# RMS attention: values taken with fp32 exponentials in four column groups and turned back, stacks built by GpSimd, projections fused and by quarters

### What does this kernel compute?

```python
q = x @ Wq.T                      # x: layernorm of the residual, (16, 128, 256)
kv = concatenate([context @ Wk.T, context @ Wv.T]).reshape(b, m, 32, 8, 2)
k, v = kv[..., 0], kv[..., 1]
q, k = rmsnorm(q), rmsnorm(k)     # over the 8 channels of a head, eps 1e-6
attn = softmax(einsum('bhnd,bhmd->bhnm', q, k) * 8 ** -0.5)
out = einsum('bhnm,bhmd->bhnd', attn, v)
residual += tanh(gate) * out
```

### What does the change do?

Exponentials are written once, as fp32, without the lift. The values' product is turned round: the values of one head (fp32, padded to 32 columns) are the stationary operand and the fp32 exponentials the moving one, with four heads in four groups of 32 columns of TensorE, so that the output comes with channels on partitions. It is copied to SBUF, transposed back in fp32, and normalised from PSUM by half tiles. The stacks, with their scaling, and the staged values are written by GpSimd. Queries and keys are transposed into one PSUM tile in turn. The projections use one weight for keys and values together (512 columns) and three PSUM buffers; context is split by quarters during the projections, with the low part by GpSimd. The normalised input is transposed once in fp32 and split behind the transpose. The roots and reciprocals of the norms go by quarters in the same stretch, as do the first two stacks and the clearing of the next layer's rows. All loops over tiles are unrolled. The diff, cut to its core:

```diff
-                def exponentials(t, r):
-                    act.wait_ge(s_S, t * NR + r + 1 + 2 * NR)
-                    act.wait_ge(s_O, t * NR + r + 1)
-                    for out in (E[:, r, :, :, :], Ep[:, r, 0, :, :, :]):
-                        last = nc.scalar.activation(out, S[:, r % 2, :, :, :], ACT.Exp, bias=lift[:, 0:1], scale=float(HD) ** -0.5)
-                    last.then_inc(s_E, 1)
...
-                def low(t, r):
-
-                    dve.wait_ge(s_E, t * NR + r + 3)
-                    nc.vector.tensor_tensor(Ep[:, r, 1, :, :, :], E[:, r, :, :, :], Ep[:, r, 0, :, :, :],
-                                            ALU.subtract).then_inc(s_El, 1)
...
-                def values(t, par, r):
-                    if r == 0:
-                        pe.wait_ge(s_osum, t + 1)
-                    pe.wait_ge(s_El, t * NR + r + 1)
-                    for i in range(NG // 2):
-                        for jj in range(2):
-                            h = (r // 2 * (NG // 2) + i) * GH + r % 2 * 2 + jj
-                            out = O[:, h // 16, h % 16 * 2 * HE:(h % 16 + 1) * 2 * HE]
-
-                            nc.tensor.matmul(out, Ep[:, r, 0, jj, i, :], vx[:, t, h, :, :].rearrange("p a d -> p (a d)"),
-                                             start=True, stop=False, skip_group_check=True)
-                            last = nc.tensor.matmul(out[:, 0:HE], Ep[:, r, 1, jj, i, :], vx[:, t, h, 0, :],
-                                                    start=False, stop=True, skip_group_check=True)
...
@@ new: normalise, transpose, split by quarters
+        def low(p):
+            dve.wait_ge(self.s_hi, p + 1)
+            nc.vector.tensor_tensor(self.target(1, p), self.turned(p), self.target(0, p), ALU.subtract).then_inc(self.s_lo, 1)
...
+        def normalise(c):
+            act.wait_ge(self.s_shift, c + 1)
+            for t in range(c * self.Q, (c + 1) * self.Q):
+                nc.scalar.activation(sh.H[:, t, :], sh.X[:, t, :], ACT.Identity, bias=self.shift[:, t:t + 1],
+                                     scale=self.rstd[:, t:t + 1]).then_inc(self.s_norm, 1)
+
+        def high(p):
+            act.wait_ge(self.s_T, p + 1)
+            nc.scalar.activation(self.target(0, p), self.turned(p), ACT.Copy).then_inc(self.s_hi, 1)
...
+    def tensor(self, pe):
+        for p in range(self.PAIRS):
+            pe.wait_ge(self.s_norm, 2 * p + 2)
+            if p >= self.BANKS:
+                pe.wait_ge(self.s_lo, p - self.BANKS + 1)
+            for i in range(2):
+                for k in range(KT):
+                    last = self.nc.tensor.transpose(self.TP[:, p % self.BANKS, i, k, :], self.sh.H[:, p * 2 + i, k * P:(k + 1) * P],
+                                                    self.sh.ident[:, :])
+            last.then_inc(self.s_T, 1)
...
@@ rms_attention: stacks by GpSimd
+        def stacks(pool, t):
+
+            par = t % 2
+            x = qkv[:, t, 0:2, :, :].rearrange("p s h d -> p (s h) d")
+            nc.gpsimd.tensor_tensor(x, x, rs[:, t, :].unsqueeze(2).to_broadcast([P, 2 * NH, HD]), ALU.mult).then_inc(s_n, 1)
+            pool.wait_ge(s_n, t + 1)
+            for side, st, second in ((0, qs, 1), (1, ks, 2)):
+                for slot in (0, second):
+                    last = nc.gpsimd.tensor_copy(st[:, par, :, slot * HD:(slot + 1) * HD], qkv[:, t, side, :, :])
+            last.then_inc(s_hi, 1)
+            pool.wait_ge(s_hi, t + 1)
+            nc.gpsimd.tensor_tensor(qs[:, par, :, 2 * HD:3 * HD], qkv[:, t, 0, :, :], qs[:, par, :, 0:HD], ALU.subtract)
+            nc.gpsimd.tensor_tensor(ks[:, par, :, HD:2 * HD], qkv[:, t, 1, :, :], ks[:, par, :, 0:HD], ALU.subtract).then_inc(s_lo, 1)
+
+        def values_staged(t):
+            nc.gpsimd.tensor_copy(vx[:, t % 2, :, 0:HD], qkv[:, t, 2, :, :]).then_inc(s_vx, 1)
...
+                        nc.gpsimd.memset(nothing[:, :], 0.0).then_inc(s_zero, 1)
+                        nc.gpsimd.memset(eps6[:, :], 1e-6).then_inc(s_zero, 1)
+                        nc.gpsimd.memset(qs[:, :, :, :], 0.0).then_inc(s_zero, 1)
+                        nc.gpsimd.memset(ks[:, :, :, :], 0.0).then_inc(s_zero, 1)
+                        nc.gpsimd.memset(vx[:, :, :, :], 0.0).then_inc(s_zero, 1)
+                        pool.wait_ge(s_zero, 5)
+                        nc.gpsimd.memset(vx[:, :, :, HD:HD + 1], 1.0).then_inc(s_zero, 1)
...
@@ projections
+                    pe.wait_ge(s_wqd, 1)
+                    pe.wait_ge(s_wkvd, 1)
+                    for t in range(NB):
+                        at = slice(t * P, (t + 1) * P)
+                        for out, x, w, s_ev, done in ((Qp[:, t % RING, 0:D], sh.hT, wq, s_q, s_Q), (KV[:, t % RING, :], cT, wkv, s_kv, s_KV)):
+                            if x is cT and t % QT == 0:
+                                pe.wait_ge(s_cl, t // QT + 1)
+                            if t >= RING:
+                                pe.wait_ge(s_ev, t - RING + 1)
+                            i = 0
+                            for a, b in PRODUCTS:
+                                for k in range(KT):
+                                    last = nc.tensor.matmul(out, x[:, a, k, at], w[:, b, k, :], start=i == 0, stop=i == 5)
+                                    i += 1
+                            last.then_inc(done, 1)
...
+                    def high(c):
+                        act.wait_ge(s_fc[c], 16)
+                        nc.scalar.activation(cT[:, 0, :, context(c)], fc[:, :, context(c)], ACT.Copy).then_inc(s_ch, 1)
+
+                    act.wait_ge(s_fq, 16)
+                    nc.scalar.activation(wq[:, 0, :, :], fq[:, :, :], ACT.Copy).then_inc(s_wqh, 1)
+                    act.wait_ge(s_fkv, 16)
+                    nc.scalar.activation(wkv[:, 0, :, :], fkv[:, :, :], ACT.Copy).then_inc(s_wkvh, 1)
+                    act.wait_ge(s_zero, 2)
+                    high(0)
+                    for t in range(NB):
+                        if t % QT == 0 and t // QT + 1 < QUARTERS:
+                            high(t // QT + 1)
+                        act.wait_ge(s_KV, t + 1)
+                        nc.scalar.activation(qkv[:, t, 1:3, :, :].rearrange("p s h d -> p (s h d)"), KV[:, t % RING, :], ACT.Copy).then_inc(s_kv, 1)
+                        act.wait_ge(s_kv, t + 1)
+                        act.wait_ge(s_q, t + 1)
+                        if t >= 2:
+                            act.wait_ge(s_ss, t - 1)
+                        nc.scalar.activation(sq[:, t % 2, :], qkv[:, t, 0:2, :, :].rearrange("p s h d -> p (s h d)"), ACT.Square).then_inc(s_sq, 1)
+                        if t % QT == 1 and t > QT:
+                            c = t // QT - 1
+                            act.wait_ge(s_ss, (c + 1) * QT)
+                            nc.scalar.activation(root[:, c * QT:(c + 1) * QT, :], ss[:, c * QT:(c + 1) * QT, :], ACT.Sqrt, bias=eps6[:, 0:1],
+                                                 scale=1.0 / HD).then_inc(s_root, 1)
+                    act.wait_ge(s_ss, NB)
+                    nc.scalar.activation(root[:, NB - QT:NB, :], ss[:, NB - QT:NB, :], ACT.Sqrt, bias=eps6[:, 0:1],
+                                         scale=1.0 / HD).then_inc(s_root, 1)
...
+                    queries(0)
+                    for t in range(NB):
+                        if t + 1 < NB:
+                            queries(t + 1)
+                        dve.wait_ge(s_sq, t + 1)
+                        nc.vector.reduce_sum(ss[:, t, :], sq[:, t % 2, :].rearrange("p (g d) -> p g d", d=HD), axis=AXX).then_inc(s_ss, 1)
+                        if t % QT == 2 and t > QT:
+                            factors(t // QT - 1)
+                    factors(QUARTERS - 1)
+
+                @block.gpsimd
+                def _(pool):
+                    for c in range(QUARTERS):
+                        pool.wait_ge(s_ch, c + 1)
+                        nc.gpsimd.tensor_tensor(cT[:, 1, :, context(c)], fc[:, :, context(c)], cT[:, 0, :, context(c)], ALU.subtract).then_inc(s_cl, 1)
+                    pool.wait_ge(s_rs, 1)
+                    for t in range(2):
+                        stacks(pool, t)
+                        values_staged(t)
...
@@ loop over tiles
+                for t in range(2, NB):
+                    pool.wait_ge(s_TK, t - 1)
+                    stacks(pool, t)
+                    pool.wait_ge(s_O, 2 * (t - 1))
+                    values_staged(t)
...
+                def queries_turned(t):
                     pe.wait_ge(s_lo, t + 1)
+                    if t:
+                        pe.wait_ge(s_kT, t)
+                    turn(t, qs, s_TQ)
+
+                def keys_turned(t):
+                    pe.wait_ge(s_qT, t + 1)
+                    turn(t, ks, s_TK)
...
+                def values(t, half):
+                    if half == 0:
+                        pe.wait_ge(s_vx, t + 1)
+                    pe.wait_ge(s_E, t * NR + half * 2 + 2)
+                    if t:
```

(91 more changed lines are left out.)

### What did one profiled run look like?

How to read it: one execution, slowest core, us unless ns; L and a number is a source line. 1 busy time by engine, 2 the same in 40 slices (tenths; PEclk the granted TensorE clock), 3 DMA queues, 4 the chain that set the end, 5 groups by cost and what they waited for, 6 DMA issues and landing times. The chain is left out here.

```text
span 2783.9 us, 54739 instructions
## 1 busy us (share of the span) xinstructions
PE 2135.9 (77%) x17577; PEld 1222.3 (44%) x17577; DVE 2098.3 (75%) x3880; ACT 1575.5 (57%) x2813; POOL 786.8 (28%) x596
## 2 busy tenths in 40 slices
PE   4748999999755658999755888888888853488655
PEld 2335555656444544888433333333333322256423
DVE  6876655555658987333766999999999987678798
ACT  3435433333337965333325999999999961355422
POOL 5720000000020005001311777777777741111000
PEclk9869999999875559999866555555555556877666
DMA  6242222222211043222200554444445420000000
GB/s 187 80 195 70 63 71 64 68 67 66 78 52 36 0 174 126 51 69 61 92 6 9 91 92 91 92 92 92 92 92 92 91 54 33 31 1 0 30 8 23
DMA packets 376618, 193.58 MB, mean 70 GB/s; under 512 B 305483, under 2 KB 348747, under 8 KB 374219
## 3 DMA queue, kind: packets, MB, share of 16 engines
q1 hardware_dynamic: 373389, 183.16, 26.4%
q0 software_dynamic: 3072, 8.39, 1.0%
HBM read 95.25 MB, written 23.09 MB: 43 GB/s over the span
## 5 line engine op out<-in xcount | busy, mean ns | idle before, releaser
L2042 ACT ACTIVATE qa_e<-qa_S,qa_nb,qa_sq 128x512 uint8<-128x512 f32 (+1 forms) x805 | 708.8, 890 | 16.1 <-DVE qa_nb L2057 9.3
L2053 DVE TENSOR_REDUCE qa_mx<-qa_S 128x1 f32<-128x512 f32 x1024 | 637.1, 682 | 25.7 <-PE qa_S L2008 23.4
L2008 PE MATMUL qa_S<-qa_kT,qa_qb 128*128 128x512 f16 x1024 | 535.7, 611 | 114.5 <-ACT qa_e L2042 102.8
L1984 POOL CAST qa_pT<-qa_eT 128x2048 bf16<-128x2048 uint8 x256 | 483.4, 1891 | 210.3 <-DMA qa_eT<-qa_e 150.4
L2008 PEld LDWEIGHTS qa_S<-qa_kT,qa_qb 128*128 128x128 f16 x1024 | 89.7, 106 | 456.0 <-ACT qa_e L2042 440.7
L859 PE MATMUL moe_G<-hT,moe_W 128*128 (+1 forms) x792 | 193.7, 381 | 7.1 <-DVE moe_zero L827 7.1
L868 PE MATMUL moe_O<-moe_W,moe_ap 128*128 (+1 forms) x1584 | 194.5, 273 | 4.1 <-DVE moe_ap L823 4.1
L2017 PEld LDWEIGHTS qa_O<-qa_V,qa_pT 128*128 128x128 bf16 x4096 | 162.1, 107 | 74.7 <-issue 66.6
L799 ACT ACTIVATE moe_ap<-moe_a 128x512 f16<-128x512 f32 x132 | 83.1, 630 | 195.5 <-DVE moe_a L821 195.5
L859 PE MATMUL moe_U<-hT,moe_W 128*128 (+1 forms) x792 | 192.7, 379 | 0.0
L1051 POOL MEMSET rms_nothing<- 128x512 f16 x1 | 0.5, 524 | 665.2 <-POOLq L964 665.2
(11 more groups left out here) (434 smaller groups left out, 3914.7 us busy)
## 6 DMA issues: line engine op xcount, KB each, us to landing
moe_wb<-weights_T SPq DMA_DIRECT2D x264, 128.0 KB, 2.9
moe_W<-in_moe_w SPq DMA_DIRECT2D x40, 384.0 KB, 11.8
moe_W<-in_moe_w SPq DMA_DIRECT2D x11, 1152.0 KB, 17.2
moe_xs_rows<-rms_nothing SPq DMA_DIRECT2D x46, 128.0 KB, 1.9
moe_ys_rows<-moe_ys SPq DMA_DIRECT2D x23, 256.0 KB, 2.1
conv_rows<-conv_parts SPq DMA_DIRECT2D x16, 256.0 KB, 3.0
qa_eT<-qa_e SPq DMA_TRANSPOSE x256, 3.1
conv_qst<-conv_rows SPq DMA_DIRECT2D x96, 32.0 KB
```

Of the source, the lines that this page charges most:

```text
L1984: nc.gpsimd.tensor_copy(pT[:, u % RING, :, :].rearrange("p (b r) q -> p b r q", r=2), pairs).then_inc(s_cast, 1)
L2008: nc.tensor.matmul(S[:, bank(m), :], qb[:, g // 2, j, g % 2, :], kT[:, g, q * QW:(q + 1) * QW], start=True, stop=True).then_inc(s_S, 1)
L2042: nc.scalar.activation(e8[:, u % RING, q * QW:(q + n) * QW], S[:, b:b + n, :].rearrange("p b c -> p (b c)"), ACT.Exp, bias=nb[:, u % 2:u % ...
L2053: nc.vector.reduce_max(mx[:, i, q:q + 1], S[:, bank(m + q), :], axis=AXX).then_inc(s_mx, 1)
```

### What were the times without the change?

| | before |
|---|---|
| median of 3 runs | 2780.93 us (2776.45 to 2784.58) |
| profiled execution | 2785.62 us, span 2783.9 us |
| mean granted TensorE clock | 0.728 |
| busy in the span: TensorE / VectorE / ScalarE / GpSimd | 77% / 75% / 57% / 28% |
| the layer in the trace | first statistics at 743.40 us, last write of X ends at 1010.07 us (1009.59 + 0.48) |
| first to last write of X in its loop | 862.5 to 1009.6 us, 15 tiles apart |

### What did the forecast say?

The prediction took ScalarE to pace the loop before and TensorE's chain after, at 7.3 us a tile. Saving 45 us in the loop and 37 in front gave 2781 - 45 - 37 = 2699 us, range 2665 to 2748.

### Faster or slower?

Faster: a run takes 3.4% less time than it did.

| | before | after |
|---|---|---|
| median | 2782.76 us (4 runs) | 2689.23 us (4 runs, 2688.23 to 2692.15) |
| ratio | | 0.9662, 95% interval 0.9649 to 0.9675 |
| profiled execution | 2785.62 us, span 2783.9 | 2689.27 us, span 2687.5 |
| the layer, from the end of the layer ahead to its last write of X | 742.01 to 1010.07, 268.1 us | 739.09 to 911.74, 172.7 us |

The kernel is 93.5 us faster, and the changed layer alone is 95.4 us shorter. The layer falls into four parts: normalisation up to the first projection, projections up to the last sum of squares or reciprocal, set-up, and the loop from its first scores. The first fence is the kernel before, the second the kernel after; after the window and its length stand the busy times of PE, PEld, DVE, ACT and POOL, the granted clock, the DMA share and GB/s.

The account below looks back on a forecast made before the run.

Parts of the forecast that it names:

- ScalarE sets the pace of the loop: Loop over tiles, kernel before: ScalarE, busy 131.19 of 148 us, paces it; with the change it needs 5.5 us a tile.
- 10.0 us of ScalarE a tile: Loop, kernel before: 8 exponentials of 1.12 us and one 1.03 us copy of turned queries in each tile.
- About 6.3 us a tile at 2.4 GHz, 10 at 1.2 GHz; I take 7.3: Loop after: TensorE's chain at either clock; 7.3 us a tile taken, 117 us in place of about 162, 45 us saved.
- dense fp32 work: Loop after: TensorE's denser work should lift the granted clock from 0.50 part of the time.
- The price of the fp32 products: Loop after: 32 fp32 products on 32 columns a tile at 0.060 us each, from the convolution's 30.9/512; 1.9 us a tile.
- The transposes back: Loop after: eight fp32 transposes a tile at 0.19 us each, from the causal layer's 48.1/256; 1.5 us a tile.
- the wait for the turned keys: Loop after: TensorE waits about 1 us a tile, since keys now share one PSUM tile with the queries.
- the four sets of scores with the 16 f16 transposes: Loop after, TensorE's chain: scores and 16 f16 transposes take about 2 us a tile at the full clock.
- GpSimd's stacks stay under the chain: Loop after: GpSimd's stacks, an estimated 5 to 6 us a tile, take no longer than TensorE's chain.
- 37 us saved in front: Ahead of the loop: quarter splits beside the projections and GpSimd's stacks cut 45 + 42 us to about 50.
- 45 + 42 us: Ahead of the loop, kernel before: 45 us of projections, then 42 us with TensorE working only 10.47 while VectorE builds stacks.
- The strongest way to a slower kernel: Loop: clock stays 0.50, GpSimd and VectorE hold each other up, 12.5 us a tile, kernel 2790 us; chance of slower 0.03.

### Why the forecast held, and where its steps missed

The forecast was 2699 us (2665 to 2748), the measured time 2689.23. The range held; several terms of the sum did not.

**The main cause.** The kernel became 93.5 us faster, and in the profiled executions the changed layer is 95.4 us shorter (the layers around it vary by a few us): 54.5 us in its loop and 40.9 in front of it. The loop no longer follows VectorE and ScalarE, which had both been nearly full (149.24 and 144.93 of 163.32 us); it follows TensorE's chain of steps, and TensorE's granted clock there is 1.00 in place of 0.50. Both are needed. With the second exponential, VectorE's difference and the products of the low part left out, a tile of the kernel before fell from 9.81 to 7.76 us at the same clock. The chain of the kernel after takes 6.43 us a tile, but at the lower level its steps add up to about 10.6 us. This is an estimate from the rows of a run in which the clock was down: two half tiles' products at 1.86 us from start to start, four sets of scores at 0.54, transposes back at 0.99 and 1.05, the queries' transposes 0.83, and the keys' transposes with their copy 1.82. That would have been no gain over 9.81.

**"ScalarE sets the pace of the loop": by the trace it was VectorE.** From 862 to 1010 us ScalarE was busy 131.19 of 148 us, but VectorE 138.98, which the forecast passed over. These are waits of the kernel before in that stretch: who waited for whom, us in total, times, the longest.

```profile
DVE rms_Ep L1201 <- ACT rms_Ep L1137: 2.5, 2, 2.2
ACT rms_E L1137 <- PE rms_S L1083: 11.9, 14, 0.9
PE rms_O L1097 <- DVE rms_osum L1182: 22.8, 14, 1.7
```

VectorE waited 3.2 us in all, 0.7 of it for TensorE, ScalarE 0.85 us in each tile, and TensorE's longest waits were for VectorE. The forecast's 10.0 us of ScalarE a tile, more than the 9.81 us that a tile took, adds up exponentials of 1.12 us that overlap: they started 1.00 us apart (888.43 and 889.43 us), and ScalarE was busy 144.93 / 16 = 9.1 us a tile, VectorE 9.3. The change relieves both, so the sum didn't suffer. No run relieved one of them alone.

**"About 6.3 us a tile at 2.4 GHz, 10 at 1.2 GHz; I take 7.3": the chain was right, the mixture wrong.** A tile took 6.43 us on average. The mis-sized term is the clock: the forecast had it up part of the time, and the trace has 1.00 from 810 to 900 us. The reason given, dense fp32 work, was not needed either: with f16 products, which take 0.41 in place of 1.08 us, the clock was 1.00 from 825 to 860 us and 0.96 behind it, and a tile took 5.65 us. A long wait did bring it down: with the stacks in one piece on VectorE, 2.82 us of waiting a tile brought 0.73 and a tile of 11.3 us. The Trainium skill, "TensorE: Matmul & The Clock Gate", section "HAM oscillation — how this bites in real kernels", describes a like pattern, bursts of matmuls that start slowly because a wait lies between them; by that page, as in this trace (1.08 us ahead of the wait, 1.94 behind it), a wait on TensorE costs more than its own length. Short waits don't settle the level by themselves: with f16 products TensorE waited 1.05 us in every tile at 1.00, while the kernel before with one exponential waited no longer at a time (1.0 us at most from 860 to 970 us) and stayed at 0.50, with TensorE busy 33.01 of 40 us. Why it stayed there, and so what lifted the clock in the kernel after, is open.

**The price of the fp32 products: close, but from a misread row.** The forecast divided the convolution's 30.9 us by 512 records and got 0.060 us. Those 512 records are 256 products, as an fp32 product has two, so the row says 0.121 us. Measured here are 35.4 / 512 = 0.069 us; the bound from that row alone would have been too high, and the hit is luck. The row was too high because its products overlap with others of 256 columns. In the timeline of the kernel before four of each, 12 times 128 columns, take 0.79 us from the start of one step to the next (89.71 to 90.50 us, at a granted clock of 1.00), 0.066 us for 128 columns. The transposes back cost 21.0 / 128 = 0.16 us against the 0.19 taken, the wait for the turned keys 0.86 us against about 1, and the four sets of scores with the 16 f16 transposes about 2.5 us against about 2, so the errors partly cancel. With the transposes back moved into that wait the tile fell by 0.78 us to 5.65, so the chain's order does set the tile. Part of this gain is that two sets of scores issued together take 0.35 us, where one takes 0.32.

**"GpSimd's stacks stay under the chain": held, but the move is worth little in the loop.** With the staged values they took 4.2 us a tile (58.32 us in the loop, for 14 tiles), under the 5 to 6 estimated. With the stacks back on VectorE, spread over its pauses, the kernel took 2690.31 us against 2689.23. In one piece at a tile's end they made it 2767.75.

**"37 us saved in front": 40.9 measured, in other places.** Projections and set-up fell from 68.8 to 42.4 us, that is 26.4 us; the other 14.5 us came from the normalisation, for which the forecast took nothing. Its base was wrong too: the 45 + 42 us that it set against 50 ended at 862 us, while the loop's first scores start at 846.75, so 15 us of the loop stood in both sums. Two misses met in a total that is nearly right. Of the set-up's 27.13 us, the forecast saw VectorE building stacks; 11.51 us of it were two of the stacks' copies, of 256 columns, that ended only with GpSimd's long difference. With GpSimd's work moved in the kernel before they took 0.49 us, and the layer became 8.6 us shorter although VectorE took over 5.15 us of that work. How the rest of the 40.9 us divides among the changes in front, no run isolates.

**The strongest way to a slower kernel** was a clock at 0.50 with GpSimd and VectorE holding each other up, 12.5 us a tile. It didn't come: VectorE's copies from PSUM took 0.68 us beside GpSimd's stacks, and 0.69 in the kernel before. But 11.3 us a tile with the stacks in the wrong place shows how near such a loop lies. (The forecast's sum for this case gives 2781 + 40 - 37 = 2784 us, not 2790.)

### What carries over to other kernels?

When a change takes work off the engines that pace a loop, sum up TensorE's chain at both levels of its clock, and look for waits in it: each wait costs its own length, and a long one can bring the clock down for the work behind it, as the 2.82 us did here. Moving the stacks to another engine was worth little by itself; what counted was whether they stood in front of something that TensorE waits for. A busy share doesn't name the engine that sets the pace; ask which engine hardly waits for another. Before a group's mean is used as a price, count its records against the loop in the source.

### What did the runs show of the hardware that was not expected?

Two VectorE copies from fp32 to f16 of 256 columns, SBUF to SBUF, took 11.51 us while GpSimd ran memsets and one long difference, and 0.49 us with GpSimd quiet. A VectorE multiplication with two SBUF inputs started at 824.49 us, inside a GpSimd memset (823.91 to 826.21), and took its usual 0.69 us. The Trainium skill, "GPSIMD Engine Reference", section "1. Specifications", names contention on the SBUF interfaces with VectorE instructions "in a 2-port perf mode or with two SBUF inputs". The copies agree with contention; the multiplication shows none. Nor do the 32 writes of X in the kernel after, which have two SBUF inputs too: each took 0.35 us, though GpSimd worked beside some of them (one started at 834.13 us, amid copies of GpSimd from 833.59 to 835.09).

The exponential of 128x1024 takes 1.023 us after and 1.119 before. The one before has its bias in a column of SBUF, the one after has none; f16 or fp32 output makes no difference (1.120 and 1.119 before, 1.023 in both types after). The Trainium skill, "ScalarE: Activation LUTs", section "What ACT_TABLE_LOAD costs", states that each [128,1] pointer operand adds about 93 ns. The trace agrees with 96 ns; over 64 exponentials that is 6 us of ScalarE's time.
